# The half-filled last tile of a split matmul: its low-part pass over 64 rows or over all 128

## The diff under test

The low-part pass of the half-filled tile multiplies all 128 rows of the low part by the same weight tile that its high-part pass used (high weights above, low weights below). The sum so takes in low weights by low part for this tile as well. The number of matmuls, their order and all else stay.

```diff
--- before.py
+++ after.py
@@ -679,13 +679,10 @@
                 pe.wait_ge(*bank_read)
                 def split_pass(g, parts, part_w, part_z, stop=False):
                     for u in range(H):
-                        rows = P
-                        if g == NG1 - 1 and u == H - 1:
-
-                            if part_w:
-                                continue
-                            rows = HALF if part_z else P
-                        mm = pe.matmul(bank[:], w[0:rows, part_w, g, u, :], parts[0:rows, part_z, u, :],
+                        if g == NG1 - 1 and u == H - 1 and part_w:
+
+                            continue
+                        mm = pe.matmul(bank[:], w[:, part_w, g, u, :], parts[:, part_z, u, :],
                                        start=False, stop=(stop and u == H - 1))
                     return mm
```

## What the kernel has to compute

```python
def _cin(x, Ws, bs):                      # x: 512 x 39 x 16
    F0 = x.shape[1]
    h = x
    outs = []
    n = len(Ws)
    for i, (W, b) in enumerate(zip(Ws, bs)):
        L = W.shape[-1]                   # 128
        Fk = h.shape[1]                   # 39, then 64, 64
        Wr = W.reshape(F0, Fk, L)
        z = jnp.einsum('bfd,bgd->bfgd', x, h)
        cur = jax.nn.relu(jnp.einsum('bfgd,fgl->bld', z, Wr) + b[None, :, None])
        if i != n - 1:
            h = cur[:, :L // 2]
            direct = cur[:, L // 2:]
        else:
            direct = cur
        outs.append(direct)
    return jnp.concatenate(outs, axis=1).sum(-1)
...
    z = _cin(e, [W0, W1, W2], [b0, b1, b2])
    h = jnp.concatenate([z, dense_ctx], axis=1)
    h = jnp.maximum(h @ W_top1 + b_top1, 0.0)
    h = jnp.maximum(h @ W_top2 + b_top2, 0.0)
    y = h @ W_top3
```

## Baseline

| | us |
|---|---|
| time, median of 3 runs | 657.67 (656.75 to 658.01) |
| the profiled execution's own time | 656.5 |
| its span | 654.7 |
| granted TensorE clock, mean | 0.99 |
| TensorE matmuls busy | 614.7 (94% of the span) |
| TensorE weight loads busy | 365.3 (56%) |
| VectorE busy | 545.0 (83%) |
| ScalarE busy | 300.4 (46%) |
| GpSimd busy | 485.2 (74%) |

### One profiled run, no edit

How to read it: one execution, slowest core, us unless ns; L and a number is a source line. 1 busy time by engine, 2 the same in 40 slices (tenths; PEclk the granted TensorE clock), 3 DMA queues, 4 the chain that set the end, 5 groups by cost and what they waited for, 6 DMA issues and landing times.

```text
span 654.7 us, 7691 instructions
## 1 busy us (share of the span) xinstructions
PE 614.7 (94%) x1949; PEld 365.3 (56%) x1949; DVE 545.0 (83%) x495; ACT 300.4 (46%) x347; POOL 485.2 (74%) x331
## 2 busy tenths in 40 slices
PE   0765999999999999999999999999999999999998
PEld 0223655456565656556665656565566656565553
DVE  0444986998989898998989898989989899989881
ACT  0322453635455454536355454645364554534333
POOL 6757798989988888979898888889788864802120
PEclk9986999999999999999999999999999999999999
DMA  7689598796969789696969698785959595947500
GB/s 226 157 215 261 153 253 247 184 243 157 259 138 256 193 201 244 160 249 140 257 140 258 153 234 210 203 245 147 257 137 256 143 252 153 218 104 186 135 1 0
DMA packets 101717, 124.75 MB, mean 191 GB/s; under 512 B 41531, under 2 KB 44475, under 8 KB 101446
## 3 DMA queue, kind: packets, MB, share of 16 engines
q1 hardware_dynamic: 96582, 123.29, 72.7%
q0 software_dynamic: 5120, 1.29, 1.6%
HBM read 121.55 MB, written 2.98 MB: 190 GB/s over the span
## 4 chain that ended last, share of the span: by engine, by line
PE 76%; POOL 14%; issue 4%; DMA 2%; SPq 2%; DVE 1%; ACT 1%; POOLq 0%; ACTq 0%
PE acc L712 35%; PE acc L688 29%; PE acc L670 10%; POOL emb L412 6%; POOL hl L257 3%; POOL z L249 3%; POOL hlb L430 2%; PE zs L784 1%; DMA xrep<-xT 1%; SPq L320 1%; DMA emb<-table,rows_sb 1%; SPq L342 1%; PE zs L732 1%; DVE zs L507 1%; DVE zf L507 1%
## 5 line engine op out<-in xcount | busy, mean ns | idle before, releaser
L688 PE MATMUL acc<-hl,w_sb 128*128 128x512 f32 (+1 forms) x640 | 244.1, 498 | 1.4 <-ACT hl L832 1.4
L507 DVE TENSOR_TENSOR zf<-xrep,h 128x1024 f32<-128x1024 f32 x160 | 193.8, 1211 | 48.0 <-ACT h L802 30.7
L832 ACT CAST hl<-zs 128x1024 fp32r<-128x1024 f32 x112 | 113.6, 1014 | 185.0 <-DVE zs L507 146.1
L412 POOL DMA_INDIRECT emb<-table,rows_sb x160 | 156.1, 976 | 55.4 <-issue 41.4
L688 PEld LDWEIGHTS acc<-hl,w_sb 128*128 128x128 f32 (+1 forms) x640 | 120.7, 190 | 106.1 <-issue 78.5
L712 PE MATMUL acc<-zf,w1f_sb 128*128 128x512 f32 x320 | 154.5, 606 | 13.1 <-DVE zf L507 13.1
L430 POOL TENSOR_TENSOR hlb<-zb,hlb 128x1024 fp32r<-128x1024 f32 x48 | 114.1, 2377 | 68.2 <-ACT hlb L825 67.9
L712 PE MATMUL acc<-zf,w2f_sb 128*128 128x512 f32 x320 | 150.8, 593 | 1.1 <-DVE zf L507 1.0
L535 DVE TENSOR_TENSOR hl<-zs,hl 128x1024 fp32r<-128x1024 f32 x112 | 136.3, 1217 | 17.6 <-ACT hl L832 17.5
L507 DVE TENSOR_TENSOR zs<-xrep,h 128x1024 f32<-128x1024 f32 x112 | 136.8, 1222 | 0.0
L257 POOL TENSOR_TENSOR hl<-z,hl 117x1024 fp32r<-117x1024 f32 (+1 forms) x57 | 120.8, 2121 | 6.6 <-ACT hl L814 6.6
(11 more groups left out here) (41 smaller groups left out, 148.7 us busy)
## 6 DMA issues: line engine op xcount, KB each, us to landing
xrep<-xT SPq DMA_DIRECT2D x304, 256.0 KB, 5.3
xb<-xT SPq DMA_DIRECT2D x112, 234.0 KB
xrep<-xT SPq DMA_DIRECT2D x32, 128.0 KB
xa<-xT SPq DMA_DIRECT2D x16, 234.0 KB
emb<-table,rows_sb POOLq DMA_INDIRECT x160
xT<-emb SPq DMA_DIRECT2D x16, 72.0 KB, 2.3
pre_dram<-xrep SPq DMA_DIRECT2D x1, 1024.0 KB, 7.7
xrep<-pre_dram SPq DMA_DIRECT2D x1, 1024.0 KB, 9.3
```

The costliest lines, as they stand in the source:

```text
L412: pool.indirect_dma_start(out=emb[0:n, q, g, :], out_offset=None, in_=table, in_offset=bass.IndirectOffsetOnAxis(ap=rows_sb[0:n, q, g:g + ...
L507: dve.tensor_tensor(dst, in0, h_of[layer][:].unsqueeze(1).to_broadcast([P, H, CN]), ALU.mult).then_inc(made, 1)
L688: mm = pe.matmul(bank[:], w[0:rows, part_w, g, u, :], parts[0:rows, part_z, u, :], start=False, stop=(stop and u == H - 1))
L832: act.copy(hl[:, made[0] % HL_RING, 0], zs[:, made[0] % 2]).then_inc(hi_made, 1)
```

## On the chip

The edit saved 1.6% of the run time.

| | before | after |
|---|---|---|
| time, median, us | 657.84 | 647.44 (646.81 to 647.63) |
| ratio, 95% interval | | 0.9843 (0.9826 to 0.986) |
| span of the profiled execution, us | 654.7 | 645.8 |
| matmuls busy, us | 614.7 | 602.6 |
| granted TensorE clock, mean | 0.99 | 0.984 |

The account below looks back on a forecast made before the run. The prediction took TensorE to set the pace: 0.77 us per chunk over 16 chunks saves 12.3 us, less 1.6 us for ScalarE's copy, so 10.7 us off 657.84 us gives 647.0 us, range 643.5 to 652.0 us.

Parts of the forecast that it names:

- TensorE sets the pace: Whole kernel: the chain of waits runs through TensorE for 76% of the span, with hardly a gap in the steady middle.
- The size: Layer-2 stretch and layer-1 stretch with the 21 matmuls behind: 0.40 and 0.37 us lost, 0.77 per chunk, 12.3 us over 16.
- The deduction: Next layer: TensorE arrives 0.4 us earlier, ScalarE's high-part copy has about 0.3 us slack; 0.1 us per chunk, 1.6 us off.
- The rival: 64-row pass: pause from accumulation group or rereading weights, doubled rows lower clock by a point; about 661 us; chance of slower 0.03.

## Review

### Why the prediction was right

**The cause.** The kernel got 10.4 us faster (657.84 to 647.44 us) because 32 matmuls over 64 rows, each standing alone among matmuls of 117 and 128 rows, became matmuls over 128 rows. Each visit to the lower half of the array held TensorE up by 0.39 to 0.40 us; at 128 rows the same matmul follows and is followed at the full pace of 0.23 us. With 65 rows in place of 64 the kernel took 647.04 us. With a second 64-row matmul directly beside the first it took 657.70 us beside 658.55 us of the kernel before in the same runs, no change; with the second one apart from the first it took 669.20 us. So what is paid for is the step from more than half of the rows to 64 and back, not the number of rows as such, not the change of it (128 to 117 and to 65 is free), and not each short matmul.

The Trainium skill, page "TensorEngine Tiling (Array Packing)", section "Tiling Modes", Key Properties, says "Changing tiling mode (not just tile) drains the TensorE", and lists 64 rows as a mode of their own. By that rule 64 rows pay and 65 do not, once per visit; these runs agree, with 0.39 to 0.40 us for a visit.

**TensorE sets the pace.** The prediction took every microsecond saved on TensorE as saved on the span. In the steady middle this held: 0.79 us per chunk left (36.17 to 35.38), and the chain lost 0.80 by its rounded rows.

**The size.** The prediction read 0.77 us per chunk by comparing the two stretches of matmuls that hold a 64-row one with an untouched stretch (2.77 us for 12 matmuls). The stretch of 11 matmuls in layer 2 was to fall from 2.94 to 2.54 us and fell to 2.54; that of 28 across the end of layer 1 was to fall from 6.83 to 6.46 and fell to 6.43. The doubled rows cost nothing: leaving the 128-row matmul out of both layers altogether shortened the chunk by 0.47 us, twice the full pace of 0.23.

**The deduction failed.** The prediction took 0.1 us off per chunk, 1.6 us in all, since TensorE would come upon ScalarE's copy of the high part too early. It did come too early, and it cost nothing. The copy and the load that needs it, after, from the timelines of ScalarE and of weight loads:

```profile
317.61 1.01 ACT L829 CAST hl<-zs 128x1024 fp32r<-128x1024 f32 x1 [2.40 <-DVE zs L507]
...
318.68 0.94 PEld L685 LDWEIGHTS acc<-hl,w_sb 128*128 128x128 f32 x4 [0.38 <-ACT hl L829]
```

The load now stands 0.38 us idle where it was 0.24, so it is 0.14 us late. But the next load follows it 0.29 us later (318.97 us) where it was 0.43, and the delay is made up: the next float32 group begins at 319.89 us, 2.64 us after the one before it at 317.25, and before the change it was 321.87 after 319.22, 2.65 us. Nothing was lost in the steady middle.

What is missing is missing at the start. 16 chunks at 0.785 us would be 12.6 us, and the kernel gained 10.4. From the fourth chunk's layer 1 to the sixteenth's are 12 distances, 9.4 us less in all, and from there to the end it took 50.3 us for 50.9: 10.0 us, which is the measured 10.4 within its interval (9.2 to 11.4 us, from the ratio). The first three chunks gave little or nothing on top. In the profiled executions the fourth chunk began layer 1 at 169.71 us before and 1.16 us later after, at 170.87 us, so their spans differ by 8.9 us; with 65 rows it was 169.96 us, and with two 64-row matmuls side by side, as slow as the kernel before, 170.62 us. So this start differs by about a microsecond between two kernels of equal time.

In these chunks VectorE waits for loads from memory (timeline of VectorE, with the idle time and its releaser in brackets), before:

```profile
44.73 1.22 DVE L507 TENSOR_TENSOR zf<-xrep,h 128x1024 f32<-128x1024 f32 x1 [3.81 <-DMA xrep<-xT]
55.38 1.22 DVE L507 TENSOR_TENSOR zf<-xrep,h 128x1024 f32<-128x1024 f32 x1 [7.16 <-DMA xrep<-xT]
```

and after:

```profile
45.96 1.22 DVE L507 TENSOR_TENSOR zf<-xrep,h 128x1024 f32<-128x1024 f32 x1 [5.15 <-DMA xrep<-xT]
58.19 1.22 DVE L507 TENSOR_TENSOR zf<-xrep,h 128x1024 f32<-128x1024 f32 x1 [8.74 <-DMA xrep<-xT]
```

TensorE's own waits between 40 and 170 us rose from 15.9 to 18.7 us (us in total, times, longest), before:

```profile
PE acc L712 <- DVE zf L507: 14.1, 6, 6.7
PE acc L688 <- ACT hl L832: 1.1, 5, 0.3
PE acc L688 <- POOL hlb L430: 0.7, 2, 0.4
```

and after:

```profile
PE acc L709 <- DVE zf L507: 15.3, 6, 7.6
PE acc L685 <- POOL hlb L430: 2.0, 2, 1.6
PE acc L685 <- ACT hl L829: 1.4, 3, 1.0
```

So the time that TensorE saved there went back into waiting, for VectorE behind its loads and for GpSimd's low parts. The granted clock had a share too: from 40 to 62 us it was 0.71 before and 0.58 after. How much each of these cost isn't shown, and no run was made with faster loads.

That the forecast came within 0.3 us of the measured 10.4 is partly luck: the 1.6 us taken off for ScalarE's copy were not lost, and about 2 us were lost at the start, for which the prediction took nothing off.

**The rival.** The prediction's way to the other side was a pause that belongs to the accumulation group or to the rereading of the same weights, with a clock lower by a point from the doubled rows, and 661 us. It did not come: one row more, with group and weights unchanged, made the pause vanish, and the granted clock was 1.00 from 200 to 600 us in both traces. Its price was low by its own terms: a point of the clock on the 76% of the span that the chain gives to TensorE is 5 us, which would be 663 us. The mean granted clock of the profiled executions did fall, from 0.990 to 0.984, but through its low stretches in the first 65 us alone.

### What to carry to other kernels

In a stream of matmuls over 117 or 128 rows, look for a lone one over 64 (fewer than 64 were not measured): its weight load stands alone in a group of its own shape, with idle time ahead of it that the profile puts down to "issue". Padding it past half of the rows with something harmless, or putting all the short ones side by side, saves 0.4 us per visit at the size of these matmuls (512 columns, float32r), and the added rows are free. Multiply only by the repetitions in which TensorE sets the pace: the first three chunks, in which it waited for VectorE and GpSimd, paid little or nothing back.

### What the runs showed of the hardware

- The limit is sharp in this stream of float32r matmuls of 512 columns: 64 rows cost 0.39 to 0.40 us per visit over the pace of 0.23 us, 65 rows nothing.
- The cost was not on the short matmul alone. Distances from start to start were 0.33, 0.42 and 0.33 us around one 64-row matmul, and 0.32, 0.34, 0.33 and 0.33 us around two, for 0.23 at full pace: the sum over the pace is the same.
- In the run without the pass the granted clock fell from 2.4 to 1.2 GHz for 3.4 us at 147.9 us, about 1 us after TensorE had stood idle 1.80 us for GpSimd. The float32 matmuls then started 0.85 us apart instead of 0.43 us.
- At full height a weight load begins about 0.23 us ahead of its own matmul, beside the one before. At a step it begins only with its own matmul: in the kernel before, the load of the 64-row tile at 329.55 us and its matmul at 329.56, the first 117-row load at 329.98 and its matmul at 329.98. The two uncovered loads, 0.18 and 0.19 us, come close to the 0.39 us of the visit, so the lost lead is likely the pause; that is a reading of the trace, not something that a run tested. The Trainium skill, page "TensorE: Matmul & The Clock Gate", Part 3 on packing small matmuls, says that a weight load is pulled ahead of matmuls in flight when it goes to other rows of the array or to the background weight buffer, and, further down, that it overlaps with them only when the row groups differ. The second, narrower statement doesn't hold in this trace: loads and matmuls of all 128 rows run beside each other, with 0.23 us from load to load for a load of 0.19 us. The measurement decides; into which buffer the loads went, no run here shows.

```profile
329.55 0.18 PEld L688 LDWEIGHTS acc<-hl,w_sb 64*128 64x128 f32 x1 [0.36 <-issue]
329.98 0.19 PEld L670 LDWEIGHTS acc<-hl,w_sb 117*128 117x128 f32 x1 [0.24 <-issue]
```
